# A decoder layer: the shared experts' work in two steps per half, in a new order within the last batch's feed-forward

### Which function is being tuned?

```python
x = _layernorm(x + attention(x))                   # 16 heads, causal, float32
x = _layernorm(x + smooth_quant_ffn(x, fside, ctx))  # int8-like: scales s, quantised x and w,
                                                   # gate/up product, silu, down product
# mixture of experts over x2
idx = top-4 of 16 experts within the best 2 of 4 groups   # "route"
y = sum over chosen e of cw * (silu(x @ w1[e]) * (x @ w3[e])) @ w2[e]
z = silu(x @ sw1) * (x @ sw3) @ sw2                # two shared experts of width 352, all tokens
x = _layernorm(x + y + z)
```

### What does the change do?

Each half becomes two steps in the list, "ha" (both up products, silu, multiplication to hg) and "hb" (the tokens of the next tile, the down product of the half before, the transpose of hg), and a written list says where they stand between the steps of the last batch's feed-forward. The subtraction of the shared experts' low parts goes from GpSimd to VectorE, and the first split stands ahead of ln1. A third buffer of tokens is added and a tile is loaded two tiles ahead. The fill of unused rows of the raw w2 goes, and so does ScalarE's copy of the last tile's tokens into its output buffer.

```diff
@@ -256,19 +256,16 @@
         first_pass = Pass(A_ONLY, (0, 0, 0, 0))
         both_pass = Pass(SEQ, first_pass.end())
 
-        halves = [("half", n, s) for n in range(MERGED) for s in range(SH)]
-        SHARED_AFTER = {
-            ("ln1",): [("split", 0)], ("wtr", 0, C - 1): [("lead",)], ("s", 0): 1, ("ws", 0): 1, ("wb", 0): 1,
-            ("xs", 0): 1, ("xq", 0): 1, ("h", 0, ST - 1): 1, ("s", 1): 1, ("ws", 1): 1, ("wb", 1): 1,
-            ("xs", 1): 1, ("xq", 1): 1, ("h", 1, ST - 1): 1, ("ln2",): 2, ("lgt",): 1, ("route",): 1}
-        ending = [("ready",)]
-        for x_ in b_steps:
-            ending.append(x_)
-            extra = SHARED_AFTER.get(x_, 0)
-            if isinstance(extra, int):
-                extra, halves = halves[:extra], halves[extra:]
-            ending += ([("split", 1)] if x_ == ("s", 0) else []) + extra
-        assert not halves, halves
+        ending = [("ready",)] + [step(word) for word in (
+            "split:0 lead ln1 ha:0:0 wtr:0:0 wtr:0:1 wtr:0:2 hb:0:0 wtr:0:3 xtr:0:0 split:1 xtr:0:1 xtr:0:2 xtr:0:3 "
+            "s:0 ha:0:1 hb:0:1 ws:0 ha:1:0 wq:0 hb:1:0 wb:0 ha:1:1 wqt:0:0 wqt:0:1 hb:1:1 wqt:0:2 wqt:0:3 xs:0 ha:2:0 "
+            "xq:0 hb:2:0 ha:2:1 xqt:0:0 xqt:0:1 xqt:0:2 xqt:0:3 hb:2:1 h:0:0 h:0:1 h:0:2 h:0:3 a2 wtr:1:0 ha:3:0 "
+            "wtr:1:1 xtr:1:0 xtr:1:1 hb:3:0 s:1 ha:3:1 hb:3:1 ws:1 ha:4:0 wq:1 hb:4:0 ha:4:1 wb:1 wqt:1:0 hb:4:1 "
+            "wqt:1:1 xs:1 ha:5:0 xq:1 hb:5:0 ha:5:1 xqt:1:0 xqt:1:1 hb:5:1 h:1:0 h:1:1 h:1:2 ha:6:0 h:1:3 ln2 hb:6:0 "
+            "ha:6:1 x2t:0 hb:6:1 x2t:1 ha:7:0 x2t:2 x2t:3 hb:7:0 lg ha:7:1 lgt route hb:7:1 ").split()]
+        assert [x for x in ending if x[0] in B_KINDS] == b_steps
+        assert [x for x in ending if x[0] in ("ha", "hb")] == [
+            (half_, n, s) for n in range(MERGED) for s in range(SH) for half_ in ("ha", "hb")]
         last_pass = Pass(ending, both_pass.end(B - 1))
 
...
         NE = NT * E
         NK = NT * TOPK
         NKF = len(KF)
-        xg = se("xg", [P, 2, D])
+        xg = se("xg", [P, 3, D])
         xgT = se("xgT", [P, 2, 2, D], F32R)
...
                 for s in range(SH):
                     if between:
                         between(n, s)
-                    half(n, s, n % 2)
+                    for kind in ("ha", "hb"):
+                        half(kind, n, s, n % 2)
 
 
...
         def _(sp):
-            def load_x(n, par):
-                sp.dma_start(xg[:, par, :], xn_v[:, n]).then_inc(s_xs[par], 16)
+            def load_x(n):
+                sp.dma_start(xg[:, n % 3, :], xn_v[:, n]).then_inc(s_xs[n % 3], 16)
 
...
 
-            def half(n, s, par):
-                if s:
+            def half(kind, n, s, par):
+                if s or kind == "ha":
                     return
                 if not is_first(n):
                     stored(n - 1, 1 - par)
-                if not is_last(n, NT):
-                    load_x(n + 1, 1 - par)
+                if n + 2 < NT:
+                    load_x(n + 2)
                 if isinstance(n, int) and 2 <= n < 4:
...
                         sp.wait_ge(s_x2st, 16 * (B - 1))
-                        load_x(0, 0)
+                        load_x(0)
+                        load_x(1)
                     elif x == ("split", 0):
                         sp.wait_ge(s_w, 64)
                         shared_expert(1)
-                    elif x[0] == "half":
-                        half(x[1], x[2], x[1] % 2)
+                    elif x[0] == "hb":
+                        half(*x, x[1] % 2)
                     elif x[0] == "ln2":
                         sp.wait_ge(s_x2, b + 1)
...
-            def split(e):
-
-                for n, (raw_, hi, lo) in enumerate(parts(e)):
-                    pool.wait_ge(s_whi, e * 3 + (n + 1))
-                    pool.tensor_tensor(lo, raw_, hi.bitcast(F32), ALU.subtract).then_inc(s_wlo if n in UP else s_w2lo, 1)
-
             n = [0]
 
...
                 for x in steps:
-                    if x[0] == "split":
-                        split(x[1])
-                    elif x[0] in ("ln1", "ln2"):
+                    if x[0] in ("ln1", "ln2"):
                         power(b, ST, halfn)
...
             def gather(j, par):
-                pool.indirect_dma_start(xg[:, par, :], None, x2_d,
+                pool.indirect_dma_start(xg[:, 1 + par, :], None, x2_d,
                                         bass.IndirectOffsetOnAxis(ap=src_i[:, j:j + 1], axis=0)).then_inc(s_gat[par], 16)
 
...
 
+            assert [n_ % 3 for n_ in range(NT - 3, NT)] == [1, 2, 0]
+            pool.wait_ge(s_ye, NT - 2)
+            gather(0, 0)
             pool.wait_ge(s_ye, NT - 1)
-            gather(0, 0)
-            pool.wait_ge(s_keep, 1)
             gather(1, 1)
             tiles(pool, one)
...
                 act.wait_ge(s_up, h + 1)
                 act.activation(silg[:, :], psUA[:, 0:F], ACT.Silu).then_inc(s_sil, 1)
 
-            def half(n, s, par):
-                if is_last(n, NT) and s == SH - 1:
-
-                    act.wait_ge(s_up, NH - 1)
-                    split(SH, 0, UP)
-                gate(SH * n + s)
-                if is_last(n, NT) and s == 0:
-
-                    act.wait_ge(s_ys[par], 8 * (n - par))
-                    act.copy(yg[:, par, :], xg[:, par, :]).then_inc(s_keep, 1)
+            def half(kind, n, s, par):
+                if kind == "ha":
+                    if is_last(n, NT) and s == SH - 1:
+
+                        act.wait_ge(s_up, NH - 1)
+                        split(SH, 0, UP)
+                    gate(SH * n + s)
+                    return
                 if s == SH - 1:
                     if is_last(n, NT):
...
                     elif x == ("ready",):
                         attention_over(act)
-                        act.wait_ge(s_zero, 2)
                     elif x[0] == "split":
                         split(x[1], x[1], UP + DOWN)
                     elif x == ("lead",):
                         high_x(0, 0)
-                    elif x[0] == "half":
-                        half(x[1], x[2], x[1] % 2)
+                    elif x[0] in ("ha", "hb"):
+                        half(*x, x[1] % 2)
                     elif x[0] == "a2":
                         at.let_go(act, ("h", 0, ST - 1))
...
 
-            def transposed(par):
+            def transposed(slot):
                 for c in range(C):
-                    mm = pe.transpose(psTX[:, c * P:(c + 1) * P], xg[:, par, c * P:(c + 1) * P], ident[:, :])
+                    mm = pe.transpose(psTX[:, c * P:(c + 1) * P], xg[:, slot, c * P:(c + 1) * P], ident[:, :])
                 mm.then_inc(s_tx, 1)
 
-            def loaded(n, par):
-
-                pe.wait_ge(s_xs[par], 8 * (n - par) + 16)
-                transposed(par)
+            def loaded(n):
+
+                pe.wait_ge(s_xs[n % 3], 16 * (n // 3) + 16)
+                transposed(n % 3)
 
             def gathered(j, par):
 
                 pe.wait_ge(s_gat[par], 8 * (j - par) + 16)
-                transposed(par)
+                transposed(1 + par)
 
...
                     pe.wait_ge(s_w2lo, s + 1)
                 down(psY[0], s, s == 0, s == SH - 1)
 
-            def half(n, s, par):
-                if s == 0:
-                    pe.wait_ge(s_xe, n + 1)
-                if isinstance(n, int) and n == 0:
-                    pe.wait_ge(s_wlo, 2 * (s + 1))
-
-                if not (is_first(n) and s == 0):
-                    pe.wait_ge(s_hm, SH * n + s)
-                up(par, s)
+            def half(kind, n, s, par):
+                if kind == "ha":
+                    if s == 0:
+                        pe.wait_ge(s_xe, n + 1)
+                    if n == 0:
+                        pe.wait_ge(s_wlo, 2 * (s + 1))
+
+                    if not (is_first(n) and s == 0):
+                        pe.wait_ge(s_hm, SH * n + s)
+                    up(par, s)
+                    return
                 if s == SH - 1 and not is_last(n, NT):
-                    loaded(n + 1, 1 - par)
+                    loaded(n + 1)
                 if s == SH - 1 and is_last(n, NT):
...
                 for x in steps:
                     if x == ("ready",):
-                        pe.wait_ge(s_zero, 2)
+                        pe.wait_ge(s_zero, 1)
                     elif x == ("lead",):
-                        loaded(0, 0)
-                    elif x[0] == "half":
-                        half(x[1], x[2], x[1] % 2)
-                    if x[0] in ("ready", "lead", "half", "split"):
+                        loaded(0)
+                    elif x[0] in ("ha", "hb"):
+                        half(*x, x[1] % 2)
+                    if x[0] in ("ready", "lead", "ha", "hb", "split"):
...
             def summed(n, par):
 
                 dve.wait_ge(s_dn, SH * n + SH)
-                if is_last(n, NT):
-                    dve.wait_ge(s_keep, 1)
-                elif not isinstance(n, int) or n >= 2:
```

(29 more changed lines are left out.)

### Where does the old version spend its time?

How to read it: one execution, slowest core, us unless ns; L and a number is a source line. 1 busy time by engine, 2 the same in 40 slices (tenths; PEclk the granted TensorE clock), 3 DMA queues, 4 the chain that set the end, 5 groups by cost and what they waited for, 6 DMA issues and landing times.

```text
span 1545.5 us, 24712 instructions
## 1 busy us (share of the span) xinstructions
PE 1388.1 (90%) x7587; PEld 1020.6 (66%) x7595; DVE 908.7 (59%) x1574; ACT 418.3 (27%) x628; POOL 341.8 (22%) x294
## 2 busy tenths in 40 slices
PE   7998998999998999957987999899999999887992
PEld 3454454444554445436776888799999999786891
DVE  2442787568865886678664787533443344656534
ACT  1132132402332133321112011222332233434423
POOL 3000000000100010031000284243443344343432
PEclk9979998899979998978998999999999999998996
DMA  8521433215212522320410101544654455859447
GB/s 266 140 74 41 148 83 99 70 56 164 69 45 68 180 80 69 132 70 14 140 61 22 42 28 35 162 84 81 139 128 82 82 135 132 234 125 271 78 82 241
DMA packets 90127, 164.28 MB, mean 106 GB/s; under 512 B 8544, under 2 KB 29536, under 8 KB 89968
## 3 DMA queue, kind: packets, MB, share of 16 engines
q1 hardware_dynamic: 73168, 122.88, 25.5%
q0 software_dynamic: 16816, 39.59, 13.8%
HBM read 113.42 MB, written 49.02 MB: 105 GB/s over the span
## 4 chain that ended last, share of the span: by engine, by line
PE 47%; issue 36%; DVE 7%; DMA 5%; POOL 2%; ACT 1%; SPq 1%; DVEq 1%; ACTq 0%; POOLq 0%
PE psUA L1006 12%; PE psUB L1006 11%; PE psY L1013 8%; PE psR L1013 4%; PE psTX L989 2%; PE psR L1098 2%; PE psTH L1022 2%; DMA room<-in_L_ffn_w_dram 2%; POOL xr L800 1%; PE psST L1188 1%; DMA xr<-in_x_dram 1%; DVE x L1478 1%; ACT w_s L860 1%; PE psOT L1207 1%; PE psR L1061 1%
## 5 line engine op out<-in xcount | busy, mean ns | idle before, releaser
L1006 PE MATMUL psUA<-w_s,xgT 128*128 (+1 forms) x1284 | 246.3, 342 | 2.1 <-DVE xgT L1384 1.8
L1006 PE MATMUL psUB<-w_s,xgT 128*128 (+1 forms) x1284 | 225.0, 324 | 0.0
L1006 PEld LDWEIGHTS psUA<-w_s,xgT 128*128 128x128 f32 x1284 | 215.5, 197 | 9.8 <-issue 8.0
L1006 PEld LDWEIGHTS psUB<-w_s,xgT 128*128 128x128 f32 x1284 | 211.3, 190 | 0.0
L830 POOL DMA_INDIRECT sx_d<-yg,dst_i x74 | 119.5, 1615 | 302.2 <-ACT yg L909 261.3
L869 ACT ACTIVATE silg<-psUA 128x352 f32<-128x352 f32 x107 | 49.6, 464 | 445.6 <-PE psUB L1006 445.6
L1013 PE MATMUL psY<-w_s,hgT 128*128 (+3 forms) x621 | 161.4, 404 | 0.2 <-issue 0.2
L1572 DVE TENSOR_REDUCE nm<-psR 128x1 f32<-128x128 f32 (+3 forms) x256 | 114.7, 487 | 69.7 <-PE psR L1176 64.6
L1393 DVE SCALAR_TENSOR_TENSOR hg<-silg,cws,psUB 128x352 f32<-128x352 f32 x75 | 43.4, 579 | 175.7 <-ACT silg L869 175.7
L1013 PEld LDWEIGHTS psY<-w_s,hgT 128*128 128x128 f32 (+1 forms) x621 | 113.4, 190 | 22.2 <-issue 0.4
L1098 PE MATMUL psR<-xT,room 128*128 128x512 f32 x256 | 120.2, 617 | 2.4 <-ACT xT L919 2.4
(11 more groups left out here) (225 smaller groups left out, 2103.3 us busy)
## 6 DMA issues: line engine op xcount, KB each, us to landing
room<-in_L_ffn_w_dram SPq DMA_DIRECT2D x32, 704.0 KB, 6.0
scr_d<-qhl SPq DMA_DIRECT2D x32, 512.0 KB, 3.7
qst<-scr_d SPq DMA_DIRECT2D x48, 256.0 KB, 3.9
kst<-scr_d SPq DMA_DIRECT2D x48, 256.0 KB, 5.9
room<-in_L_ffn_w_dram SPq DMA_DIRECT2D x16, 512.0 KB, 7.2
xt<-in_x_dram SPq DMA_DIRECT2D x5, 1024.0 KB, 7.8
xr<-in_x_dram SPq DMA_DIRECT2D x4, 1024.0 KB, 5.4
breg<-in_fside_BxS2xS_dram SPq DMA_DIRECT2D x4, 1024.0 KB, 8.0
```

Of the source, the lines that this page charges most:

```text
L1006: mm = pe.matmul(t[:, 0:F], xgT[:, par, a_, c * P:(c + 1) * P], w[:, buf, b_, c, :], start=(c == 0 and n == 0), stop=(c == C - 1 and n == ...
```

### What were the times without the change?

| | |
|---|---|
| time, median of 3 | 1549.02 us (1548.85 to 1554.98) |
| profiled execution's own time | 1547.28 us |
| span of the profile | 1545.5 us |
| busy: PE, PEld | 1388.1 us (90%), 1020.6 us (66%) |
| busy: DVE, ACT, POOL | 908.7 us (59%), 418.3 us (27%), 341.8 us (22%) |
| chain of waits, by engine | PE 47%, issue 36%, DVE 7%, DMA 5%, POOL 2% |
| mean granted TensorE clock | 0.937 |

### What happened to the run time?

Change in run time: -1.3%.

The changed kernel takes 1530.91 us (median of 4 runs, 1521.12 to 1532.66) against 1548.93 us before: a ratio of 0.9873, 95% interval 0.9845 to 0.9900, so 18.0 us less where 12 were forecast. The profiled execution took 1531.23 us, its span is 1529.4 us.

A forecast was written before the change was run, and what follows sets the result against it. The prediction took VectorE as the limit where attention ends. Engine move 5 us and one more half 6 us make 11, the end 0, the clock 1: 1549 - 12 = 1537 us, range 1529 to 1545.

The forecast's parts named there:

- What bounds the kernel at the start (VectorE): Where attention ends: VectorE is the limit, busy 32.5 of 36.4 us, while TensorE does 11.8 us of work.
- The engine move takes 5 us off VectorE's chain: Both splits on VectorE: 10 us of subtractions replace about 9 + 6 us of stretched operations and a few more; 5 us gained.
- One more half in the hole, 6 us; together 11 us: Splitting before ln1 starts up products earlier, so one more half, about 6 us, fits; 11 us with the engine move.
- Net 0 at the end: From ln2 to route: about 4 us less from earlier hg and loads, about 4 us more wait at route.
- takes away PE's wait behind the normalisation: At ln2: hg made before ln2 and route removes this wait; with the earlier load about 4 us less.
- the 4 us forecast: At route: less work is left beside it, so the 7.12 us wait grows by about 4 us.
- The load two tiles ahead takes the x load out of the store's way: At the end: x loads no longer meet the store; with hg made earlier about 4 us less.
- A warmer clock gives 1 us: On TensorE: a somewhat warmer granted clock saves 1 us.
- The way it might have ended slower: About 1553 us if VectorE, with 10 us more work and halves cut in two, delays PE about 1 us in most halves.

### Why the direction and the range were right, and which terms were not

The measure here is the stretch from the end of attention (the fill of psTH) to the first product of the routing counts: 186.3 us before, 168.0 after. Its start reaches to the first product of tile 1, its end begins with the residual sum of ln2.

The main cause of the 18 us is the order of the steps at the start and in the middle of the last batch's feed-forward. With the old order put back, and the third buffer and GpSimd's subtractions kept, the kernel took 1549.15 us, ratio 1.0011 to the kernel before. With the new order and the subtractions on GpSimd as before, it took 1529.68 us, ratio 0.9891, against 0.9873 for the whole change. The stretch, and in brackets its start and the rest:

| subtractions on | old order | new order |
|---|---|---|
| GpSimd | 186.3 us (46.0 + 140.3); with the third buffer 185.6 (45.2 + 140.4) | 168.1 us (30.5 + 137.7) |
| VectorE | 179.0 us (38.4 + 140.6), two buffers | 168.0 us (30.1 + 137.9) |

So the order gives 17.5 us with the subtractions on GpSimd: 14.7 at the start and 2.8 behind it. It does two things there. Some 11 us are better placing: with the subtractions on VectorE, where no operation is held, the two orders still differ by 11.0 us (the new one has the third buffer, worth 0.7 us in the old order), though VectorE is busy for 119.4 and 117.6 us. TensorE then has the first up product under the normalisation and products of the shared experts under VectorE's long steps. The other 6 to 7 us are VectorE time no longer lost beside GpSimd. The new order gives them too, since GpSimd's work then lies beside operations that aren't held (VectorE is busy for 126.4 us in the old order and 114.9 in the new). This second share is read from busy times and not isolated by a run.

- **What bounds the kernel at the start (VectorE): right.** VectorE did 40.5 us of work in the first 46.0 us and TensorE 21.4. TensorE's idle time in that stage fell from 24.6 to 9.4 us.
- **"The engine move takes 5 us off VectorE's chain": somewhat too small, and needed only in the old order.** Alone it gave 7.3 us of the stretch (ratio 0.9952). Beside the new order it gives nothing (168.1 and 168.0 us). What the parts gain alone doesn't add up: 7.3 and 17.5 us alone are 18.3 together. A sum is right only if the second part is counted on top of the first, 7.3 and then 11.0 us, as the prediction did with its 5 and 6 us. The prices of the held operations, 10.66 us where 1.9 are due and so on, hold only for what stands beside a subtraction. Ahead of ln1, GpSimd's 9.71 us fell beside statistics, which aren't held. Beside both splits together only three small operations were held, 7.4 us in place of 0.5, and VectorE had 9.65 us of subtractions less.
- **"One more half in the hole, 6 us; together 11 us": the term that was mis-sized.** The order is worth 11.0 us on top of the engine move, and the start as a whole gave 15.2 us of idle time. The place of the first split alone, ahead of ln1 instead of behind it, is worth 3.8 us of the stretch (5.0 us between the medians, 1535.90 and 1530.91).
- **The middle was left out of the sum.** There TensorE's idle time fell from 4.7 to 1.0 us; what went were waits for ScalarE's copies of the transposed operands and for VectorE's rescaling of the product (4.5 us of waits there before, 0.8 after).
- **"Net 0 at the end": right as a sum.** With the old order of the end alone put back, the kernel took 1529.72 us and the stretch was 168.3 us against 168.0. The wait at route was 7.15 us in place of 11.28, close to the 4 us forecast. But "takes away PE's wait behind the normalisation" was wrong: TensorE waits 3.6 us there with the new order and 4.49 with the old. Against the longer wait at route stand this 0.9 us and 1.8 us of waits around the logits that the new order doesn't have; all waits of the end are 13.4 us with its old order and 14.9 with the new.
- **"The load two tiles ahead takes the x load out of the store's way": too small, and not only there.** In the old order the load, with the two removals below, is worth 0.7 us of the stretch. With the new order and each tile loaded one tile ahead the kernel took 1542.86 us and the stretch was 11.7 us longer, all of it behind the start; TensorE waited 9.7 us more for tokens, 5.0 of them behind the store. In the new order the sum that frees the load stands later on VectorE, so without the earlier load nearly two thirds of the gain are lost again. It is a condition of the gain and hardly a gain by itself. That run kept the third buffer; whether a load one tile ahead, but issued in front of the store, would do as well was not tried.
- **"A warmer clock gives 1 us": right in size, the cause not shown.** The same 797 matmuls took 0.9 us less, at a granted clock of 0.91 in place of 0.88. But their time in the other runs doesn't follow this mean: 144.17 us at 0.91 with the load one tile ahead, 141.49 at 0.90 with the first split behind ln1.
- **The way it might have ended slower** (1 us more of waits in most of sixteen halves) did not happen: with 9.65 us of subtractions more, VectorE was busy for 9.7 us less in all, mainly since no operation of its own was held.

So the direction was right for the stated reason, and the forecast came out 6 us short because both of its main terms were too small: 5 us for 7.3, and 6 us for an order that, with the middle and the earlier load, is worth 11.0. The 1 us for the clock is within these measured values.

The removal of the fill and of ScalarE's copy was not tried by itself; in the old order they and the earlier load together are worth 0.7 us of the stretch, and nothing that can be measured in the time. The rest of the program varies by some us: over the eight profiled executions the stretch begins at 666.2 to 670.7 us, and 690.4 to 693.5 us follow it. The stretch by the trace is therefore the sharper measure of what the change does.

### What carries over to other kernels?

Before you add the gains of two parts of a change, ask whether they empty the same hole: the subtractions moved to VectorE paid 7.3 us alone, the new order 17.5 us alone, and both 18.3 us together. When steps are reordered, follow the load that each later step frees: its lead is set by where the freeing step now stands. In the new order, with loads one tile ahead, TensorE wanted a tile 0.6 us behind the issue of its load where it had been 5.3 us, and issuing it one tile earlier was then worth 11.7 us, against 0.7 in the old order. Two engines that block one another need not be parted; here it was enough to put beside each other the operations that don't block (168.1 us against 168.0).

### What did the runs show of the hardware?

Some VectorE operations that meet a GpSimd subtraction are held until that ends, however small they are, and others run at their length. In the kernel before, the first operation on a 128x4 tile took 3.13 us beside a GpSimd subtraction of about 3.2 us, and the reciprocal behind it, started while the next subtraction ran, 0.18 us:

```profile
692.53 3.13 DVE L1604 TENSOR_SCALAR sm<-small 128x4 f32<-128x4 f32 x1 [1.12 <-POOL small L783]
695.70 0.18 DVE L1606 RECIPROCAL rsm<-sm 128x4 f32<-128x4 f32 x1
```

```profile
692.47 6.28 POOL L735 TENSOR_TENSOR w_s<-room,w_s 128x1408 fp32r<-128x1408 f32 x2
```

With the new order and the subtractions left on GpSimd, a tensor-scalar on 128x4 ended at 677.31 us, where the three subtractions beside it ended at 677.29, and this pair stood beside the third subtraction of the second split:

```profile
687.90 0.18 DVE L1594 RECIPROCAL ram<-amw 128x4 f32<-128x4 f32 x1
688.11 3.17 DVE L1596 SCALAR_TENSOR_TENSOR small<-amx,ram 128x4 f32<-128x4 f32 x1
```

So not the size decides, but the kind of operation and where its inputs lie; the runs don't part these two. Tensor-scalar forms with all inputs in SBUF (10.66 and 6.68 us for four, 3.13 and 3.02 for one) and a scalar-tensor-tensor form with two inputs in SBUF (3.17 us) were held. Batch statistics from SBUF (2.46 us for four), reductions from PSUM (2.47 us for four), the reciprocal (0.18 us) and a tensor-tensor form with one of its two inputs in PSUM (0.56 us) ran at their length. The Trainium skill, SBUF — State Buffer, section "Who interferes with whom", says that a VectorE instruction in a two-port mode, or with two SBUF inputs against a GpSimd one that reads SBUF, waits for the shared pair of ports for the whole instruction of the other if that began first, and that `tensor_reduce` on trn2 never does. The rows agree with that rule; it says nothing by name of batch statistics and of the reciprocal, which these rows show free.

The subtraction of three weight parts takes 9.71 us on GpSimd and 4.83 us on VectorE, so moving it costs VectorE half of what it frees on GpSimd.
